# Nine pieces turned before dispatch's first score, late row maxima, expert rows in halves, a shared first normalisation

### What is the reference?

```python
x = layernorm(x + dilated_attention(x))
# experts: the best of 8 per row
route = softmax(x @ router_w + router_b); best = argmax(route)
a, g = split(x @ w1[best]); y = (silu(a) * g) @ w2[best]
x = layernorm(x + y * max(route))
# linear attention
q, k, v = split(x @ W); q, k = elu(q) + 1, elu(k) + 1
V = q @ (k.T @ v) / (q @ k.sum() + EPS)
x = layernorm(x + V)
# soft experts: 64 experts of 32 slots
logits = einsum('bmd,dnp->bmnp', x, phi)
dispatch = softmax(logits, axis=0)          # over the batch of 4
combine = softmax(logits.reshape(b, m, n * p), axis=-1)
slots = einsum('bmd,bmnp->bnpd', x, dispatch)
y = einsum('bnpd,nde->bnpe', slots, W) + b
x = layernorm(x + einsum('bnpd,bmnp->bmd', y, combine))
```

### Which lines change?

In `experts` the gated product, its copy and its subtraction are done in two halves, each with its own count of the semaphore, and TensorE turns and contracts by halves; for the first tile TensorE turns the identity 4, 8 and 8 times at three places. In `linear_attention` VectorE normalises tiles 4 to 7 of the first batch, ScalarE tiles 0 to 3. In `dispatch` the first score comes after piece 8 instead of 5, the second after 11, the third and the fourth after 14, and the orders of ScalarE, VectorE and GpSimd follow; the last three row maxima are taken after the last step.

```diff
+halves = [slice(h * (FK // 2), (h + 1) * (FK // 2)) for h in range(2)]
 ys_tiles = ys_dram.rearrange("(t p) d -> t p d", p=P)
...
             wait(pe, silu_ready, t)
+            if isinstance(t, int) and t == 0:
+                keep_turning(nc, c, psY[:, 0:P], 4)
             for n in range(4):
                 if n == 2:
-                    wait(pe, hs_ready, t)
+                    wait(pe, hs_ready, 2 * t)
                 first = True
...
             last.then_inc(x_turned, 1)
+            if first:
+                keep_turning(nc, c, psY[:, 0:P], 8)
         t = s - 2
...
             pe.wait_ge(w.split, e * 4 + 4)
-            pe.wait_ge(hl_ready, t + 1)
             wait(pe, yo_ready, t)
...
             for k in range(FK):
+                if k % (FK // 2) == 0:
+                    pe.wait_ge(hl_ready, 2 * t + (k // (FK // 2) + 1))
                 for hpart, wpart in ((hh, w.hi2), (hh, w.lo2), (hl, w.hi2)):
...
         if live(t):
-            pe.wait_ge(hs_ready, t + 1)
-            wait(pe, hl_ready, t)
+            wait(pe, hl_ready, 2 * t)
+            if isinstance(t, int) and t == 0:
+                keep_turning(nc, c, psY[:, 0:P], 8)
             for k in range(FK):
+                if k % (FK // 2) == 0:
+                    pe.wait_ge(hs_ready, 2 * t + (k // (FK // 2) + 1))
                 last = nc.tensor.transpose(psHT[:, k, :], hs[:, k * P:(k + 1) * P], c["ident"][:])
-            last.then_inc(h_turned, 1)
+                if k % (FK // 2) == FK // 2 - 1:
+                    last.then_inc(h_turned, 1)
...
             act.wait_ge(a_ready, t + 1)
-            wait(act, hs_ready, t)
+            wait(act, hs_ready, 2 * t)
             nc.scalar.activation(act_a[:], psH[:, 0:2, :].rearrange("p a b -> p (a b)"), ACT.Silu).then_inc(silu_ready, 1)
...
         if live(t):
-            act.wait_ge(h_turned, t + 1)
             wait(act, y_raw, t)
-            nc.scalar.activation(hh[:], psHT[:], ACT.Copy).then_inc(hh_ready, 1)
+            for h in range(2):
+                act.wait_ge(h_turned, 2 * t + (h + 1))
+                nc.scalar.activation(hh[:, halves[h], :], psHT[:, halves[h], :], ACT.Copy).then_inc(hh_ready, 1)
         t = s + 1
...
             dve.wait_ge(g_ready, t + 1)
-            wait(dve, h_turned, t)
-            v.tensor_tensor(hs[:], psH[:, 2:4, :].rearrange("p a b -> p (a b)"), act_a[:], ALU.mult).then_inc(hs_ready, 1)
+            wait(dve, h_turned, 2 * t)
+            for h in range(2):
+                cols = slice(h * NB, (h + 1) * NB)
+                v.tensor_tensor(hs[:, cols], psH[:, 2 + h, :], act_a[:, cols], ALU.mult).then_inc(hs_ready, 1)
         t = s
...
         if live(t):
-            dve.wait_ge(hh_ready, t + 1)
-            v.tensor_tensor(hl[:], psHT[:], hh[:].bitcast(F32), ALU.subtract).then_inc(hl_ready, 1)
+            for h in range(2):
+                dve.wait_ge(hh_ready, 2 * t + (h + 1))
+                v.tensor_tensor(hl[:, halves[h], :], psHT[:, halves[h], :], hh[:, halves[h], :].bitcast(F32),
+                                ALU.subtract).then_inc(hl_ready, 1)
...
 psO = [m.ps(f"psO{i}", [P, NB]) for i in range(2)]
-names = ("w_loaded", "wh_ready", "wl_ready", "summed", "turned", "xh_ready", "xl_ready", "q_raw", "q_read", "q_ready",
+names = ("w_loaded", "w_split", "summed", "turned", "xh_ready", "xl_ready", "q_raw", "q_read", "q_ready",
          "k_raw", "kv_read", "k_ready", "added", "kv_ready", "o_raw", "den_ready", "z_ready", "o_ready", "constants_set",
          "stat_in", "stat_out", "root_in_ready", "root_out_ready", "normed", "finished", "chain")
-(w_loaded, wh_ready, wl_ready, summed, turned, xh_ready, xl_ready, q_raw, q_read, q_ready,
+(w_loaded, w_split, summed, turned, xh_ready, xl_ready, q_raw, q_read, q_ready,
  k_raw, kv_read, k_ready, added, kv_ready, o_raw, den_ready, z_ready, o_ready, constants_set,
...
 x_loaded = [m.sem(f"x_loaded{i}") for i in range(B)]
+normed_late = m.sem("normed_late")
+SHARED = TB // 2
...
         t = s * TB + j
-        wait(pe, normed, t + 1)
+        if SHARED <= t < TB:
+            wait(pe, normed_late, t - SHARED + 1)
+        else:
+            wait(pe, normed, t + 1 if s == 0 else t + 1 - SHARED)
         wait(pe, q_read, 2 * s * NQ)
...
         if s == 0:
-            pe.wait_ge(wh_ready, 1)
-            pe.wait_ge(wl_ready, 1)
+            pe.wait_ge(w_split, 2)
         if s < B:
...
     act.wait_ge(w_loaded, 16)
-    a_.activation(wh[:], w_raw[:], ACT.Copy).then_inc(wh_ready, 1)
+    a_.activation(wh[:], w_raw[:], ACT.Copy).then_inc(w_split, 1)
     act.wait_ge(constants_set, KB + 1)
-    for j in range(TB):
+    for j in range(SHARED):
         norm_in(0, j)
...
         dve.wait_ge(x_loaded[s], 16)
-        wait(dve, normed, s * TB)
+        wait(dve, normed, s * TB - SHARED)
+        if s == 1:
+            wait(dve, normed_late, TB - SHARED)
         v.scalar_tensor_tensor(xb[:, j, :], yg[:, t, :], route["prob"][:, t:t + 1], x[:, t, :], ALU.mult, ALU.add).then_inc(summed, 1)
...
         wait(dve, stat_in, s * TB + TB)
-        wait(dve, normed, s * TB)
+        wait(dve, normed, s * TB - SHARED)
         root(0, root_in_ready)
+        if s == 0:
+            dve.wait_ge(root_in_ready, 1)
+            for j in range(SHARED, TB):
+                v.tensor_scalar(x[:, j, :], xb[:, j, :], mean[0][:, j:j + 1], rstd[0][:, j:j + 1],
+                                ALU.subtract, ALU.mult).then_inc(normed_late, 1)
...
     v.memset(zero[:], 0.0).then_inc(constants_set, 1)
-    dve.wait_ge(wh_ready, 1)
-    v.tensor_tensor(wl[:], w_raw[:], wh[:].bitcast(F32), ALU.subtract).then_inc(wl_ready, 1)
+    dve.wait_ge(w_split, 1)
+    v.tensor_tensor(wl[:], w_raw[:], wh[:].bitcast(F32), ALU.subtract).then_inc(w_split, 1)
     for s in range(B + 1):
...
-SCORE_AFTER = {5: 0, 9: 1, 13: 2}
-EARLY_STEPS = len(SCORE_AFTER)
+SCORE_AFTER = {8: (0,), 11: (1,), 14: (2, 3)}
+SCORED = 4
+LATE_PEAKS = 3
+EARLY_STEPS = 3
...
     def step(k, mc, half, fresh=False, draining=False):
-        if not draining and not (fresh and mc in SCORE_AFTER.values()):
+        if not draining and not (fresh and mc < SCORED):
             score(k, mc, half)
...
         turn(g)
-        if g in SCORE_AFTER:
-            score(0, SCORE_AFTER[g], slice(0, 1))
+        for mc in SCORE_AFTER.get(g, ()):
+            score(0, mc, slice(0, 1))
     for mc in range(MC):
...
-    for n in range(0, 5):
+    for n in range(0, 3):
         high(n)
     high_of_phi(0, slice(0, 1))
-    high(5)
+    for n in range(3, 9):
+        high(n)
     first_half(0, 0, 0)
-    for n in range(6, 8):
+    for n in range(9, 11):
         high(n)
     second_half(0, 0)
-    for n in range(8, 10):
-        high(n)
+    high(11)
     exponent(0, 0)
     first_half(0, 1, 1)
-    for n in range(10, 12):
+    for n in range(12, 14):
         high(n)
     second_half(1, 1)
-    for n in range(12, 14):
-        high(n)
+    high(14)
     exponent(1, 1)
     first_half(0, 2, 2)
-    for n in range(14, PIECES):
-        high(n)
+    high(15)
     second_half(2, 2)
...
     step(0, 0, fresh=True)
-    for j in range(5, MC):
+    for j in range(5, 7):
         natural_rest(j)
-    for mc in range(1, MC):
+    step(0, 1, fresh=True)
+    natural_rest(7)
+    for mc in range(2, MC):
         step(0, mc, fresh=True)
...
-    def step(k, mc, after, fresh=False, ending=False):
+    def peak(k, mc):
+        v.tensor_reduce(rowmax[:].rearrange("p (b j) k -> p b j k", b=B)[:, :, mc, bass.ds(k, 1)].rearrange("p b a -> p (b a)"),
+                        raw[mc % 4][:], X, ALU.max).then_inc(peaked, 1)
+
+    def step(k, mc, after, fresh=False, ending=False, late=False):
         g = k * MC + mc
...
             low_of_phi(k + 1, after)
-        v.tensor_reduce(rowmax[:].rearrange("p (b j) k -> p b j k", b=B)[:, :, mc, bass.ds(k, 1)].rearrange("p b a -> p (b a)"),
-                        raw[mc % 4][:], X, ALU.max).then_inc(peaked, 1)
-
-    for n in range(0, 5):
+        if not late:
+            peak(k, mc)
+
+    for n in range(0, 3):
         low(n)
     low_of_phi(0, slice(0, 1))
-    for n in range(5, 8):
+    for n in range(3, 9):
         low(n)
     step(0, 0, slice(1, 2), fresh=True)
-    for n in range(8, 12):
+    for n in range(9, 12):
         low(n)
...
     for mc in range(MC):
-        step(NBLK - 1, mc, slice(0, 1), ending=mc == MC - 1)
+        step(NBLK - 1, mc, slice(0, 1), ending=mc == MC - 1, late=mc >= MC - LATE_PEAKS)
+    for mc in range(MC - LATE_PEAKS, MC):
+        peak(NBLK - 1, mc)
     wait(dve, peaked, NBLK * MC)
```

### Where does the old version spend its time?

How to read it: one execution, slowest core, us unless ns; L and a number is a source line. 1 busy time by engine, 2 the same in 40 slices (tenths; PEclk the granted TensorE clock), 3 DMA queues, 4 the chain that set the end, 5 groups by cost and what they waited for, 6 DMA issues and landing times. The chain is left out here.

```text
span 1475.5 us, 29057 instructions
## 1 busy us (share of the span) xinstructions
PE 1373.0 (93%) x9341; PEld 1209.6 (82%) x9342; DVE 885.6 (60%) x1769; ACT 656.2 (44%) x1171; POOL 793.4 (54%) x694
## 2 busy tenths in 40 slices
PE   7996799999999995799988999999999999999997
PEld 3544588788888884677778999999999988999997
DVE  5788422222332232677569888988987954666655
ACT  4554333233333331566634534544544535555553
POOL 6663187777770002422029977977977957350500
PEclk9998799999999997799999999999999999999999
DMA  4112325222220002310032363573573577465450
GB/s 168 53 36 72 134 82 160 97 100 96 100 100 14 14 15 87 117 58 1 1 100 86 94 193 106 171 192 113 164 192 114 163 236 278 157 215 185 160 194 30
DMA packets 112525, 171.47 MB, mean 116 GB/s; under 512 B 6384, under 2 KB 97648, under 8 KB 106320
## 3 DMA queue, kind: packets, MB, share of 16 engines
q1 hardware_dynamic: 103440, 156.27, 33.0%
q0 software_dynamic: 3408, 9.31, 2.3%
q10 hardware_dynamic: 5616, 5.11, 1.0%
HBM read 115.22 MB, written 55.44 MB: 116 GB/s over the span
## 5 line engine op out<-in xcount | busy, mean ns | idle before, releaser
L2074 PE MATMUL comb_psO<-hand_parts,comb_eh 128*128 (+1 forms) x1024 | 197.5, 291 | 1.2 <-DVE comb_el L2174 1.2
L1747 ACT ACTIVATE disp_raw<-disp_psL 128x512 f32<-128x512 f32 x128 | 76.5, 598 | 206.2 <-PE disp_psL L1659 113.4
L2074 PEld LDWEIGHTS comb_psO<-hand_parts,comb_eh 128*128 128x128 f32 x1024 | 155.7, 189 | 1.9 <-DVE comb_el L2174 1.9
L1659 PE MATMUL disp_psL<-disp_ph,hand_xh 128*128 (+1 forms) x512 | 148.4, 290 | 3.0 <-DVE disp_pl L1886 1.9
L1659 PE MATMUL disp_psL<-disp_ph,hand_xl 128*128 (+1 forms) x512 | 145.5, 284 | 0.0
L1659 PE MATMUL disp_psL<-disp_pl,hand_xh 128*128 (+1 forms) x512 | 145.4, 284 | 0.0
L2074 PE MATMUL comb_psO<-hand_parts,comb_el 128*128 (+1 forms) x512 | 143.3, 280 | 0.0
L2174 DVE TENSOR_TENSOR comb_el<-comb_psT,comb_eh 128x512 fp32r<-128x512 f32 x128 | 87.9, 688 | 85.8 <-ACT comb_eh L2108 83.0
L1683 PE MATMUL disp_psS<-disp_e,last_x 128*128 128x256 f32 x512 | 132.6, 382 | 4.8 <-POOL disp_e L1843 4.8
L1075 DVE TENSOR_TENSOR moe_hs<-moe_psH,moe_act_a 128x1024 f32<-128x1024 f32 x39 | 47.8, 1225 | 145.6 <-PE moe_psH L979 145.6
L979 PE MATMUL moe_psH<-w_hi,moe_xh 128*128 x312 | 127.9, 410 | 6.6 <-POOL w_lo L889 4.5
(11 more groups left out here) (284 smaller groups left out, 3953.8 us busy)
## 6 DMA issues: line engine op xcount, KB each, us to landing
logits<-disp_raw SPq DMA_DIRECT2D x64, 512.0 KB, 4.1
hand_e<-logits SPq DMA_DIRECT2D x32, 1024.0 KB, 6.9
w_raw<-in_w SPq DMA_DIRECT2D x8, 2048.0 KB, 7.7
disp_wt<-in_w_slot SPq DMA_DIRECT2D x16, 1024.0 KB, 9.9
w_raw<-in_w SPq DMA_DIRECT2D x8, 1024.0 KB, 10.4
slot_y<-disp_slots SPq DMA_DIRECT2D x64, 128.0 KB, 3.0
disp_bt<-in_b_slot SPq DMA_DIRECT2D x15, 512.0 KB, 4.8
comb_y_in<-slot_y SPq DMA_DIRECT2D x3, 2048.0 KB, 11.2
```

The costliest lines, as they stand in the source:

```text
L1659: last = nc.tensor.matmul(psL[p][:, b, :], xp[:, kd, t * P:(t + 1) * P], pp[:, half, kd, :].rearrange("p a n -> p (a n)"), start=b % 2 == ...
L1747: nc.scalar.activation(raw[mc % 4][:, half * 2:half * 2 + 2, :], psL[l_bank[mc]][:, half * 2:half * 2 + 2, :], ACT.Copy).then_inc(copied, 1)
L2074: last = nc.tensor.matmul(psO[j % 2][:, 0:D], ep[s % EB][:, i, :], yp[:, bass.ds(odd, 1), ch * D:(ch + 1) * D].rearrange("p a d -> p (a d) ...
```

### How fast was the old version?

| what | us |
|---|---|
| median of 3 runs | 1479.98 (1479.94 to 1480.49) |
| the profiled execution, its own time | 1477.25 |
| its span | 1475.5 |
| experts' loop, 183 to 578: TensorE busy, granted clock | 380.71 of 395.00, 0.98 |
| linear attention, 578 to 754 | 145.57 of 176.00, 0.92 |
| start of dispatch, 754 to 790 | 28.24 of 36.00, 0.91 |
| dispatch's steady part, 790 to 1200 | 407.95 of 410.00, 1.00 |
| end of dispatch, 1200 to 1227 | 21.93 of 27.00, 1.00 |
| GpSimd at the end of dispatch: idle before its share at 1201.95, for VectorE's inverse | 0.17 |
| VectorE at the end of dispatch: the last row maximum, one instruction at 1205.53 | 1.16 |
| ScalarE's copy and VectorE's subtraction of one tile of middle rows | 1.02 and 1.23 |

### What was predicted before the run?

TensorE was taken to bound the long loops, so only the seams between stages pay: 1.0 + 2.0 + 2.0 + 2.3 = 7.3 us, less some absorbed, gives 1473.0 us, range 1469.0 to 1477.3.

### Did it help?

New time over old: 0.9974, so close to no change.

| | before | after |
|---|---|---|
| median, us | 1479.98 (11 runs, 1477.43 to 1481.73) | 1476.07 (11 runs, 1470.87 to 1477.40) |
| the profiled execution, own time and span, us | 1477.25, 1475.5 | 1476.07, 1474.3 |
| experts, start of the first projection, us | 183.89 | 184.65 |
| last turning of middle rows to the next stage's first load, us | 10.82 | 7.99 |
| linear attention, first normalised tile to first projection, us | 6.50 | 4.35 |

The ratio of the times is 0.9974, 95% interval 0.9965 to 0.9983: 3.9 us less.

The account below looks back on a forecast made before the run.

Parts of the forecast that it names:

- Dispatch's start: Start of dispatch: VectorE's second step 1.9 us earlier, shares that TensorE waits for about 2.3 us earlier; gain 2.3 us.
- the first score 0.5 us later: Start of dispatch: the first score was to start about 0.5 us later than at 759.89 us.
- The late maxima: End of dispatch: 0.3 us gain at most, but they delay the first outputs' load; queue nearly full, so taken as 0.
- The first tile of the experts: Experts' start: first half 0.5 us earlier, half of 1.6 us low-clock loss spared, four turns cost 0.45; sum 1.0 us.
- The last tile: Experts' end: contraction starts in halves 1.5 us earlier, and 0.7 us of low clock may go; 2.0 us.
- The shared normalisation: Linear attention's first batch: four of eight tiles on VectorE, so split copy and projection come 2.0 us earlier.
- Extra waits against register values: Experts, rival: two extra waits per tile hold TensorE's queue 0.3 us in 39 tiles, 11.7 us, 1484.4 us; slower 0.03.

### Why the forecast total was too large, and its sign right

The change took 3.9 us off (ratio 0.9974), where 7.0 us were forecast, 1473.0 us; the measured 1476.07 us lies inside the range of 1469.0 to 1477.3. The gain comes from the end of the experts and from the first batch of linear attention: each of these parts alone took 3.0 us off (ratio 0.998), and with only the two the kernel took 1473.90 us against 1479.26, ratio 0.9955 (0.9938 to 0.9972), 5.4 us less by the medians and 6.7 by the ratio. Dispatch's part gives nothing, and most likely takes back 1.5 to 3 us, the difference between those two numbers and the 3.9 us of the whole. The intervals of the two ratios overlap, so this size stays open. That the time came out inside the range is in part luck: the two terms that paid gave more than was forecast for them, by a clock that one had too small and the other left out, and this covered part of what was missing at the starts of the experts and of dispatch.

- Dispatch's start was forecast to give 2.3 us, because VectorE's second step and GpSimd's first shares would come earlier. This is the step that failed: GpSimd, whose work was put in another order and not made less, gave the gain back. With the same clock in the first score, the first contraction did come 1.1 to 1.2 us earlier after the first turning: 25.92 and 25.90 us against 27.00 at the low clock, 24.40 against 25.6 at the full one. ScalarE's third exponential, too, was ready 0.7 to 0.8 us earlier (28.9 against 29.6, and 27.4 against 28.2). But GpSimd's sum of it began at the same distance as ever: 29.73 and 29.71 us against 29.65 at the low clock, 28.21 against 28.24 at the full one, as GpSimd now makes its last low part of x (1.27 us) in front of that sum, and before it had that behind it. By the fifth score nearly all of it was spent (33.02 and 33.00 us against 33.05 at the low clock, 31.51 against 31.65 to 32.12 at the full one), and up to the copy of the last slots nothing was left (457.79 and 458.15 us against 457.89, and 456.83 against 456.05 to 456.92). With the order alone the ratio was 0.9995 (0.9978 to 1.0011).
- In the same step I put the first score 0.5 us later; it came 1.5 to 1.9 us later (7.03, 6.67 and 6.67 us after the first turning, against 5.15 to 5.16 in all five traces of the old order). Low parts on VectorE set the pace of the turning (TensorE waited 1.77 us for one of them), so three more pieces in front are three more of them in front of the score, and the phi subtraction ran beside GpSimd at 1.50 us instead of 0.72.
- The clock of the first score is a matter of chance, which one trace before and one after can't tell. In the profile of before, 14 of its 24 matmuls ran at the low clock (0.41 us each) after a pause of 1.87 us; in four more traces of the same order, after 1.85 or 1.86 us, all ran at full clock (0.28), and the first contraction came 1.4 us earlier. With the new order 11 and 15 of the 24 ran at the low clock in two traces, and none in the third. Whether the new order makes the low clock more frequent is open.
- The late maxima were set to 0, since the load of the first outputs was thought to lie in a nearly full queue. The load did go out about 1.8 us later against the rest of the stage (3.23 us ahead of the slots' copy in both traces with late maxima, 4.77 to 5.36 in the six others). Its landing took 13.40 and 12.14 us against 13.40 to 15.11, so part of the delay was given back; that a full queue did this fits and is not shown. Besides, combine's first turnings ran at the low clock in both traces with late maxima (2.79 and 2.65 us against 1.50 in the others). From the slots' copy to combine's last product it is 256.64 and 255.55 us with late maxima, and 253.74 to 255.28 without, in the mean 1.8 us more. In the times this is not shown: with the late maxima alone it was 1479.46 us against 1478.97, ratio 1.001 (0.9999 to 1.0021), and taking them out of the changed kernel made no measurable difference (1475.14 us, ratio 0.9972). They bought nothing: GpSimd had a gap of only 0.17 us there. Why the clock was low just there is open; a pause of 2.98 us in the kernel with the experts' part alone was followed by full clock.
- The first tile of the experts was forecast to give 1.0 us (the terms named for it, 0.5 + 0.8 - 0.45, come to 0.85). Slow matmuls were gone and the turning came without a wait, but the second projection started 8.9 us after the first one as before, and the 1.5 us that the full clock gave ended in a longer wait: GpSimd computes the low parts of the second expert's weights between its gathers at a fixed pace, one piece and one gather every 1.61 us, and TensorE waited 3.76 us for them instead of 2.42. That wait ended 56.9 to 57.0 us after the first projection in the four traces with this part and 57.1 to 57.2 in the four without it. One of these last had the full clock by chance and waited 4.00 us, and it came no further. I had the waits for low weights in front of me in the page and didn't ask whether they run by TensorE's time or by GpSimd's. Up to the third such wait the traces with this part are 0.9 us shorter in the mean (115.7 to 117.0 us against 116.6 to 117.6); whether that is the part's or chance was not separated.
- The last tile was forecast to give 2.0 us, 1.5 for the earlier contraction and some 0.7 for the clock. Up to the next stage's first load it gave 2.83, in all four traces: the contraction started 1.29 us earlier against the last turning, and behind a pause of 1.24 us instead of 2.52 the clock stayed up, so that it took 3.11 us instead of 4.63. In the four traces without this part it took 4.59 to 4.63 us. In three of the four the load after it took 1.4 to 1.8 us longer to become useful (9.53, 9.97 and 9.94 us, against 8.1 to 8.2), which nothing here explains; up to the first sum of linear attention 1.0 to 1.5 us were kept in those three and 2.9 in the fourth. With this part alone (all of the experts' changes) the kernel took 3.0 us less (ratio 0.998, 0.9968 to 0.9992).
- The shared normalisation was forecast to give 2.0 us. The chain became 2.0 to 2.2 us shorter as forecast, and the clock, which was left out of that term, added to it: TensorE's pause of 2.09 us vanished and the projection had 0 to 3 slow matmuls instead of 3 to 7. Over the stretch up to the second batch's first output it is 2.8 us (means 32.40 and 29.55), and with this part alone the time fell by 3.0 us (ratio 0.998, 0.9968 to 0.9991).
- Extra waits against register values in each expert tile were feared to cost 0.3 us a tile, 11.7 us in all (1473.0 + 11.7 is 1484.7 us, not the 1484.4 given for it). No run shows such a price: from the third wait for low weights to the last tile's turning it was 267.16 to 267.22 us in the four traces without them and 267.27 to 267.30 in the four with them.

The Trainium skill, "TensorE: Matmul & The Clock Gate", section "What's actually happening", says that the gated clock depends on how busy TensorE has been and that the moment of the change depends on where the matmuls happen to fall. These traces agree: one and the same code, with pauses of 1.87 and 1.86 us, gave 0.41 us a matmul in one execution and 0.28 in four.

### What carries over to other kernels?

Before an earlier start is booked as a gain, look for the next wait on an engine that runs at its own pace: here GpSimd swallowed the gain at the start of the experts (the wait for its weights grew from 2.42 to 3.76 us) and at the start of dispatch (its third sum came no earlier). A gain at the end of a stage, or in a chain with nothing to overlap, was kept for the greater part. Work that is taken off the front of a chain has to be checked against what sends out the next load: three row maxima moved to the end held back a load that the next stage waits for. And where a pause of about 2 us precedes the stretch, one trace tells only one of two clocks: compare traces in which the clock was the same.

### What did the runs show of the hardware?

The granted clock after a pause of 1.85 to 1.87 us was full in four of five executions and low in one; with the new order, after 1.76 to 1.77 us, it fell in two of three. In the last tile of the experts it was low for most of 24 matmuls after a pause of 2.52 to 2.56 us in four of four traces, and full after 1.23 or 1.24 us in the four others. At the start of combine it was low after 1.96 and 3.13 us, and full after 2.98, 2.49 and 2.04 us. A 1.75 MB load at the same place of the program took 12.14 to 15.11 us from issue to use in eight traces: 12.14 and 13.40 us in the two in which it went out late, 13.40 to 15.11 in the six others. A phi subtraction of 128x512 took 0.72 us, and 1.50 us beside a running GpSimd operation; a subtraction of the same size with one input in the memory that TensorE writes took 0.68 us beside the same work.
